# One decoder layer on one core: mirrored M columns loaded with two blocks swapped, so that the first join is one 64x64 product per unit

### Which function is being tuned?

```python
Sm = Sm * jnp.exp(g_)[..., None, None]
kv = jnp.einsum('bhk,bhkv->bhv', k_, Sm)
delta = (v_ - kv) * b_[..., None]
Sm = Sm + jnp.einsum('bhk,bhv->bhkv', k_, delta)
o = jnp.einsum('bhk,bhkv->bhv', q_, Sm)
```

### Which lines change?

SP loads Mt in eight pieces where it loaded it in four. Each 32-row block first gets only the 64 columns that `x_part` reads on the diagonal side ("own"). The rows 64 to 127 then get the columns 64 to 127 too, in four pieces of 32 x 32 per unit with the two column blocks swapped. The part of rows 0 to 63 that nobody reads is no longer loaded. With the columns swapped one product of 64 columns of weights per unit gives both mirrored blocks. The counts of the semaphore `d_M` grow from 96 to 160 a solve.

```diff
-                sp.wait_ge(on["d_M"], 96 * s + 32)
+                sp.wait_ge(on["d_M"], 160 * s + 32)
...
                 for q in range(4):
-                    sp.dma_start(Mt[rows(3 - q)], M_units[rows(q), 4:8]).then_inc(on["d_M"], 16)
+                    own = slice(0, 64) if q < 2 else slice(64, 128)
+                    sp.dma_start(Mt[rows(3 - q), :, own], M_units[rows(q), 4:8, own]).then_inc(on["d_M"], 16)
+                for q in range(2):
+                    for k in (2, 3):
+                        sp.dma_start(Mt[rows(3 - q), :, rows(5 - k)], M_units[rows(q), 4:8, rows(k)]).then_inc(on["d_M"], 16)
...
-                pe.wait_ge(on["d_M"], 96 * (s + 1))
+                pe.wait_ge(on["d_M"], 160 * (s + 1))
...
-                for q in (2, 3):
-                    mm = pe.matmul(x64[at(i + 4, q), i], lhsT=Mt[hi, i, rows(q)], rhs=T64[hi, i, :], start=True, stop=True)
+                mm = pe.matmul(x64[lo, i], lhsT=Mt[hi, i, hi], rhs=T64[hi, i, :], start=True, stop=True)
```

### What does the profiler show before the change?

The page is one execution under the profiler, slowest core; times in us unless marked ns, Lnnn a source line. Parts: engine busy times, 40 slices in busy tenths (PEclk is TensorE's granted clock), DMA queues, the critical chain, the costliest instruction groups (busy, mean ns, idle before and its releaser), DMA issues. The chain is left out here.

```text
span 3109.4 us, 79479 instructions
## 1 busy us (share of the span) xinstructions
PE 2949.2 (95%) x29096; PEld 2419.4 (78%) x29096; DVE 2671.0 (86%) x6317; ACT 1935.2 (62%) x6258; POOL 634.4 (20%) x911
## 2 busy tenths in 40 slices
PE   6999999999999999999999999999999999649998
PEld 3788888888888888888888888888888888536665
DVE  4798989898988889898989898889888888789984
ACT  4576666666767666666667666666676766533332
POOL 1121212121212121111212121112121211162320
PEclk9899999999999999999999999999999999859999
DMA  7433434333433343433343333333343333020000
GB/s 259 141 88 107 121 108 123 105 117 103 123 107 118 89 123 109 123 100 122 96 128 89 103 115 110 121 108 115 105 121 107 116 92 101 22 99 21 28 14 17
DMA packets 454952, 319.96 MB, mean 103 GB/s; under 512 B 244003, under 2 KB 407971, under 8 KB 436902
## 3 DMA queue, kind: packets, MB, share of 16 engines
q1 hardware_dynamic: 454566, 314.87, 34.1%
HBM read 247.26 MB, written 50.73 MB: 96 GB/s over the span
## 5 line engine op out<-in xcount | busy, mean ns | idle before, releaser
L1077 DVE SCALAR_TENSOR_TENSOR conv<-xb,convw,conv 128x512 f32<-128x512 f32 x768 | 591.6, 774 | 97.6 <-ACT conv L786 82.8
L569 PE MATMUL bank<-x_hi,w_hi 128*128 128x512 f32 x1024 | 429.4, 419 | 10.1 <-PEq L263 6.4
L569 PE MATMUL bank<-x_hi,w_lo 128*128 128x512 f32 x1024 | 402.9, 393 | 0.0
L569 PE MATMUL bank<-x_lo,w_hi 128*128 128x512 f32 x1024 | 400.2, 391 | 0.0
L780 ACT ACTIVATE xb<-bank 128x512 f32<-128x512 f32 x256 | 161.7, 632 | 302.5 <-PE bank L569 277.9
L581 PE MATMUL bank<-w_hi,x_hi 128*128 128x256 f32 x1024 | 303.1, 296 | 1.6 <-ACT conv L786 1.6
L581 PE MATMUL bank<-w_lo,x_hi 128*128 128x256 f32 x1024 | 289.6, 283 | 0.0
L581 PE MATMUL bank<-w_hi,x_lo 128*128 128x256 f32 x1024 | 289.6, 283 | 0.0
L1160 POOL TENSOR_TENSOR small<-small,half 128x4 f32<-128x4 f32 x64 | 64.5, 1008 | 1047.7 <-DVE small L904 1047.7
L1188 POOL COPY halo<-xb 128x12 f32<-128x12 f32 x256 | 93.3, 365 | 863.3 <-ACT xb L780 863.3
L569 PEld LDWEIGHTS bank<-x_hi,w_hi 128*128 128x128 f32 x1024 | 193.8, 189 | 47.4 <-issue 10.1
(11 more groups left out here) (266 smaller groups left out, 7644.5 us busy)
## 6 DMA issues: line engine op xcount, KB each, us to landing
x_hi<-x_hi_scratch SPq DMA_DIRECT2D x63, 1024.0 KB, 5.0
x_lo<-x_lo_scratch SPq DMA_DIRECT2D x63, 1024.0 KB, 8.2
E<-decay_scratch SPq DMA_DIRECT2D x64, 512.0 KB, 5.4
M_scratch<-M SPq DMA_DIRECT2D x128, 256.0 KB, 2.2
w_raw<-in_w_proj SPq DMA_DIRECT2D x64, 384.0 KB, 8.5
Mt<-M_scratch SPq DMA_DIRECT2D x256, 64.0 KB, 2.0
U<-Ut SPq DMA_DIRECT2D x256, 64.0 KB, 2.0
w_raw<-in_w_out SPq DMA_DIRECT2D x32, 256.0 KB, 2.9
```

The source lines that it names most:

```text
L569: mm = pe.matmul(banks[j % 2][:].rearrange("p (b t) -> p b t", b=B), lhsT=t[f"w_{p}"][:, k, j, :], rhs=t[f"x_{q}"][:, k], start=i == 0, st ...
L1077: dve.scalar_tensor_tensor(out=y3, in0=xb[:, :, i:i + C], scalar=t["convw"][:, j, i:i + 1], in1=y3, op0=ALU.mult, op1=ALU.add).then_inc(on ...
```

### How long did it take before?

| | |
|---|---|
| time of the kernel, median of 3 runs | 3113.66 us (3106.82 to 3114.77) |
| the profiled execution, its own time | 3111.22 us |
| its span from the first to the last instruction | 3109.4 us |
| PE busy | 2949.2 us, 95% |
| DVE busy | 2671.0 us, 86% |
| ACT busy | 1935.2 us, 62% |
| first joins, from the first to the last | 111.1 to 2694.3 us, 64 of them |

### What did the forecast say?

PE looked like the bound, with DVE close behind. Of 1.33 us saved per join, 2.14 us in four rounds would remain, 34 us over 63 rounds: 3111.2 less 34 is 3077, given as 3078 us, range 3047 to 3105.

### What happened to the run time?

Run time went down by 0.98%.

| | before | after |
|---|---|---|
| median of 4 runs | 3110.89 us (3106.82 to 3114.77) | 3082.28 us (3075.53 to 3084.14) |
| ratio | | 0.9902, interval 0.9886 to 0.9919 |
| profiled execution, own time / span | 3111.2 / 3109.4 us | 3084.14 / 3082.4 us |

A forecast was written before the change was run, and what follows sets the result against it.

The forecast's parts named there:

- The size of the join: First join on PE: taken to shrink from 1.95 to 0.62 us, like the second join, saving 1.33 us a round.
- The rival in which only the removed instructions count: First join: only eight fewer instructions count, 0.24 us a round, 11 us in all, about 3100 us; chance 0.10.
- The loads at nothing: SP's four extra issues for Mt: E issued 1.93 us later, within SP's wait for DVE; costed at 0.
- The slower rival: DMA: late E delays T and Tc, lengthening two rounds of four; at most 53 us lost, giving 3132 us; chance 0.08.
- The 3.3 us of cover: SP's queue: after E's later issue, 3.3 us left of SP's wait for DVE ahead of T_scratch.
- U_done: turn_kq on PE: its second transposes wait for ACT's copy, so about 1.0 of the 1.33 us pass on.
- Kind 1 to 2, nothing: M of kind 1 to M of kind 2: DVE sets this leg, so 0 is gained.
- the product O with `sz`: A DVE operation taking 1.79 us at one moment and 0.69 at another; counted as part of the range.
- Kind 2 to 3, 0.57 us: M of kind 2 to M of kind 3: PE offers 1.0 us, DVE takes the 0.57 it waited for the gram product.
- Kind 0 to 1, 0.57 us: M of kind 0 to M of kind 1: PE offers 1.0 us, DVE takes the 0.57 it waited at M.
- The sum: Four legs from M to M: 0 + 0.57 + 1.0 + 0.57 = 2.14 us in four rounds, 34 us over 63 rounds.
- What would show it: Trace signs: join of 0.62 us, longer waits ahead of xf and for Xc, R and N, none at M in kinds 1 and 3.

The follow-up runs named there:

- e1: Kernel before with the eight loads and column swap, but still the old join of twelve products; 3110.46 us beside 3109.39 us before.
- e8: Kernel after with the old two-product join only where the join ends a round of kind 3; 3089.88 us beside 3109.39 us before.
- e3: Kernel after with ACT's join_b copies ahead of silu of tap 3; 3073.26 us beside 3105.37 us before.
- e7: Kernel after with the old two-product join only where the join ends a round of kind 1; 3081.46 us beside 3109.39 us before.
- e12: Kernel after with the old two-product join only where the join ends a round of kind 2; 3092.57 us beside 3107.56 us before.
- e11: e10 with one operation of DVE's tap 2 and one of tap 3 moved later in kinds 1 and 2; 3053.48 us beside 3107.56 us before.
- e5: Kernel after with ACT's join_b copies ahead of silu and DVE's read split around M; 3062.28 us beside 3106.94 us before.
- e9: Kernel after with, in kind 1, six more gate products ahead of the first transposes of R; 3072.87 us beside 3105.37 us before.
- e10: Kernel after with join_b copies early, read split around M, E ahead of Mt, kind 1 gate products ahead of R; 3056.01 us beside 3106.94 us before.

### Why was the prediction right, and where it was not?

- **The size of the join.** 0.62 us was taken from the second join; 0.61 us was measured. The new join alternates between the same two operands, M8 and Mt, so it is the change of shape that the old join paid for, not these operands. The Trainium skill (TensorEngine Tiling (Array Packing), Tiling Modes, Key Properties) says that a change of tiling mode drains TensorE. The trace is in line with it: 0.26 and 0.23 us between the starts of two shapes, 0.06 us per pair in one shape. The rival in which only the removed instructions count (3100 us) is out.
- **The loads at nothing.** Right (e1): 0.07%, and 0.17% at most. The slower rival, bounded at 53 us, has no support: DVE's waits for Tc are 5.0 us instead of 2.0 in the kernel after, but 2.3 us in e1 with the same loads and 2.1 us in e8. The 3.3 us of cover that were to be left ahead of T_scratch are what SP waits there.
- **U_done.** 0.33 us were forecast to be lost in turn_kq on the way to kind 0; it is 0.25 us (1.29 - 1.04). The leg passes on 1.0 us as forecast (e8: 1.01), though from before to after its median fell by 0.87 and its mean by 0.75. With U_done early (e3) the leg is 0.35 us shorter.
- **Kind 1 to 2, nothing.** Right for the join of this leg, as e7 shows. The leg is 0.37 us shorter all the same (42.95 to 42.58), with the old join in it too (42.56). The 14 legs at 42.94 to 42.97 us before and the 8 at 42.51 to 42.58 us after differ by 0.41 us in the mean, and 0.32 of it is one operation of DVE, the product O with `sz` (L1029, L1032 after), which the prediction named and left to the range. DVE's wait for the taps' input is 0.35 us shorter, but its wait for N takes 0.27 of that back, which is what the prediction expected of it. What makes the operation shorter is not shown. The loads alone (e1: 42.96) and the joins of the other legs that were put back (e8: 42.62, e12: 42.63) don't bring the 0.37 us back; the join in the leg from kind 0 to 1, just ahead of this one, was put back in no kernel. In the mean, falls of the clock and late Rs make this leg 0.31 us longer than before.
- **Kind 2 to 3, 0.57 us.** Too small: 1.07 us in the median, 1.01 in the mean. The wait at M gave its 0.57 (e12 brings it back), and another 0.16 hang on this join (e12: 0.73). 0.29 us hang on the join of the leg before (e7: 40.85). The prediction gave each leg only what its own join offers at its M, and that step was wrong here.
- **Kind 0 to 1, 0.57 us.** 0.26 us in the median and 0.47 in the mean, so somewhat too large. The wait at M is gone as forecast, but DVE waits 0.23 us more for Tc and 0.15 us more for the second Xc, both means of the leg. The shortest of these legs went from 39.22 to 38.49 us, and the other kernels with the short join had medians of 38.16 to 38.95 us.
- **The sum.** 2.14 us in four rounds were forecast. The medians of the legs give 163.04 - 160.47 = 2.57 us, which would be 40 us, and the means 163.79 - 161.87 = 1.92, 30 us. What lies between is not in any term of the forecast: rounds in which R is late and rounds in which PE's clock falls, below. Leg by leg the means gave -0.31, 1.01, 0.75 and 0.47 us where 0, 0.57, 1.0 and 0.57 were forecast. The join's size and the way in which PE and DVE share it out were right in the main; that the sum comes so close is in part luck, since legs that gave more and rounds that lost time nearly cancel.
- **What would show it.** Seen as written: the waits at M in kinds 1 and 3 gone, N's grown from 39.2 us (33 times) to 53.8 (55 times), R's grown. Three signs were wrong. ACT's wait ahead of xf was to grow and fell from 215.5 to 131.7 us: the join's product comes 1.3 us earlier, and it is silu behind it that waits 84 us more for DVE's taps (85.4 to 169.3). PE's wait for Xc in kind 1 was to go from 1.2 to 2.0 us and stayed at 1.2: PE's new idle time stands at U_done and at R instead. And the legs from kinds 1 and 2 were not to be shorter than by 0 and 0.6 us; they are, by 0.37 and 1.07. (The prediction contradicts itself here: it lets kind 2 lose about 0.6 us and, two sentences on, takes a shorter round of kind 2 for a sign of being wrong.) Counted from join to join the four rounds lost 1.15, 0.33, 0.56 and 0.57 us, which is the same 2.6 us cut in another way.

PE was given 1.75 us of idle time in the four rounds above. The experiments e3 to e11, other than e7 and e8, went for it. By the ratios e11 has 0.81 points more than the change, 25 us, and 0.47 of them come with starting M ahead of half of the read and having U_done early (e5). What holds it then looks like DVE: the median of the leg from kind 1 to 2 came nowhere below 41.87 us, and DVE is busy for 38.73 us of such a round.

### What carries over to other kernels?

Count the changes of a product's tile shape on PE before its columns: twelve small products with seven changes of shape among them took 1.34 us more than eight products of one shape that do the same work, and by the spacing in one shape the four products fewer are worth only about 0.24 us of that. Before taking work from the engine that is busy for 95%, look at who waits for whom in each kind of round, since here only 2.61 of 5.36 us in four rounds came out. And check a leg's forecast by putting the old code back in that leg alone: e7 and e8 told a leg that gives nothing from one that gives all within one kernel each. Look at the leg behind it too: in e7 the 0.3 us stood there.

### What was not expected of the hardware?

With less work PE's clock is lower. The mean granted clock of an execution is 0.976 to 0.979 in all executions of the kernel before and 0.977 or 0.978 in the ten of e1_loads_only, and 0.974 to 0.976 in the four of the kernel after. In the traces, the kernel before has no fall of the granted clock between 120 and 2600 us, nor has e1_loads_only. The kernel after has four there. One of them, timeline of PE and windows over it:

```profile
999.82 0.28 PE L584 MATMUL bank<-w_hi,x_hi 128*128 128x256 f32 x1
999.94 0.28 PE L584 MATMUL bank<-w_lo,x_hi 128*128 128x256 f32 x1
1000.05 0.28 PE L584 MATMUL bank<-w_hi,x_lo 128*128 128x256 f32 x1
1001.37 0.63 PE L543 MATMUL bank<-eye,R 128*128 128x128 f32 x4 [1.03 <-ACT R L755]
1003.21 1.08 PE L449 MATMUL bank<-Xc,Uc 32*32 32x32 f32 x64 [1.21 <-DVE Xc L990]
1004.59 0.42 PE L584 MATMUL bank<-w_lo,x_hi 128*128 128x256 f32 x1
1004.80 0.41 PE L584 MATMUL bank<-w_hi,x_lo 128*128 128x256 f32 x1
...
1003.20:1010.00 6.80, 6.79 (x140) 5.59 (x144) 4.65 (x9) 3.44 (x8) 1.28 (x1) 0.55 0.46 161
1010.00:1013.00 3.00, 3.00 (x53) 2.27 (x39) 2.83 (x12) 0.38 (x1) 0.00 (x0) 1.00 0.80 339
```

PE was idle for 1.03 us, busy for 0.63, and idle for 1.21. Then the granted clock is 0.55 over 6.8 us, that is its level of 1.2 GHz for most of it, and the products of L584 start 0.21 us apart instead of 0.12. In the other three falls it is 0.53 over 3.6 us each. Ahead of each of the four stands a wait for R of 0.76 to 1.34 us and, close behind it, one for Xc of 0.17 to 1.22 us; but other rounds have 1.1 and 1.2 us of these waits and no fall, so the two waits are not enough by themselves. The work lost, worked out from these shares, is 0.45 x 6.8 + 3 x 0.47 x 3.6 = 8.1 us, beside a gain of 28.6. The four legs with a fall are 2.2 to 2.9 us longer than the medians of their kinds, 10.5 us together. The traces of the kernels with the short join have between none (e5) and seven (e12) falls, 36 in all, and 32 of these lie in a leg from kind 1 to 2, where PE waits for Xc. That idle time of PE brings them on fits this place, and e9, which takes idle time from just there, had one; but e10, which does so too, had three, and the number varies between like kernels, so the cause is not shown.
